# Balanced assignment in scaled shares, with VectorE's loop moved by one step

## What was changed

Round 1 is computed as before, in logarithms with maxima. Then ScalarE makes the shares, exp(la + 69), and rounds 2 to 20 work on them: a factor is the reciprocal of a sum, times the constant e^69 that keeps the shares scaled. The sums of every round are kept. After rounds 10 and 20 their logarithms are taken in one instruction each for rows and columns, added up over the rounds and subtracted from `la`; after round 10 the shares are made anew from `la`. VectorE's loop goes over steps 1 to 28, so it unrolls step 29 and no longer step 1. Two fills of constants and the first increments of some semaphores go from GpSimd to VectorE.

```diff
+            dve.wait_ge(shares_made, 1)
+            ch.link(V.tensor_reduce(cols_, by_expert(shares), X, ALU.add))
...
+            def subtract_logs(first, last):
+                dve.wait_ge(rows_logged, 1 if last == HALF else 2)
+                ch.link(V.tensor_reduce(rows_, row_logs[:, first + (first == 0):last, :].rearrange("p n t -> p t n"), X, ALU.add))
+                ch.link(V.tensor_tensor(la[:, :, :], la[:, :, :], per_head(rows_, E), ALU.subtract))
+                dve.wait_ge(cols_logged, 1 if last == HALF else 2)
+                ch.link(V.tensor_reduce(colm, col_logs[:, first:last, :].rearrange("p n e -> p e n"), X, ALU.add))
+                ch.link(V.tensor_tensor(la[:, :, :], la[:, :, :], over_tiles(colm), ALU.subtract))
+
+            for n in range(1, ROUNDS):
+                if n == HALF:
+                    subtract_logs(0, HALF)
+                    dve.wait_ge(shares_made, 2)
                 else:
-                    wait_act(r, n - 1, 4)
-                    ch.link(V.tensor_tensor(sd, sd, over_tiles(coll), ALU.subtract))
-                assert ch.n == after_shift(n)
-                ch.mark(V.tensor_reduce(colm, by_expert(sd), X, ALU.max))
-                wait_act(r, n, 1)
-                ch.mark(V.tensor_reduce(rows_, se, X, ALU.add))
-                wait_pe(r, n, 1)
-                ch.mark(V.tensor_reduce(cmx, psF[0][0:E, 0:P], X, ALU.max))
-                wait_act(r, n, 2)
-                ch.link(V.tensor_tensor(sd, sd, per_head(rowl, E), ALU.subtract))
-                wait_pe(r, n, 2)
-                ch.link(V.tensor_tensor(la[:, :, :], sd, over_tiles(psF[1][:, 0:E]), ALU.subtract))
...
+                    dve.wait_ge(cols_summed, n)
+                    ch.link(V.reciprocal(col_inv, col_sums(n - 1)))
+                    ch.link(V.scalar_tensor_tensor(shares, over_tiles(col_inv), SPREAD, shares, ALU.mult, ALU.mult))
+                ch.link(V.tensor_reduce(row_sums[:, n, :], shares, X, ALU.add))
+                ch.link(V.reciprocal(row_inv, row_sums[:, n, :]))
+                ch.link(V.scalar_tensor_tensor(shares, per_head(row_inv, E), SPREAD, shares, ALU.mult, ALU.mult))
+                ch.link(V.tensor_reduce(cols_, by_expert(shares), X, ALU.add))
+                assert ch.n == shares_at(n)
+            subtract_logs(HALF, ROUNDS)
...
+            def logs(first, last):
+                r = slice(first + (first == 0), last)
+                act.wait_ge(sk_dve, shares_at(last - 1) - 3)
+                A(row_logs[:, r, :], row_sums[:, r, :], ACT.Ln, scale=TOKENS / E / SPREAD).then_inc(rows_logged, 1)
+                act.wait_ge(cols_summed, last)
+                A(col_logs[:, first:last, :], psB[0][:, first * E:last * E].rearrange("p (n e) -> p n e", e=E), ACT.Ln, scale=E / TOKENS / SPREAD).then_inc(cols_logged, 1)
+
+            logs(0, HALF)
+            act.wait_ge(sk_dve, shares_at(HALF - 1) + SK_LOGS)
+            A(shares, la[:, :, :], ACT.Exp, bias=log_spread).then_inc(shares_made, 1)
+            logs(HALF, ROUNDS)
...
+            for n in range(ROUNDS):
+                pe.wait_ge(sk_dve, shares_at(n))
+                MM(col_sums(n), ones[:, :], cols_, start=True, stop=True).then_inc(cols_summed, 1)
...
-            pool.memset(ones[:, :], 1.0).then_inc(consts, 1)
-            pool.memset(state[:, :], 0.0).then_inc(consts, 1)
...
+            V.memset(ones[:, :], 1.0).then_inc(consts, 1)
+            V.memset(state[:, :], 0.0).then_inc(consts, 1)
...
             step(0, 0, True, True, False)
-            step(1, 1, True, True, True)
-            with dve.Fori(1, PAIRS) as i:
+            with dve.Fori(0, PAIRS - 1) as i:
                 for p in range(2):
-                    step(2 * i + p, p, True, True, True)
+                    step(2 * i + p + 1, 1 - p, True, True, True)
+            step(TILES - 3, 1, True, True, True)
             step(TILES - 2, 0, True, False, True)
```

More of the change, by code:

```diff
@@ L59 @@
 ROOT_MAGIC = 1597463007.0
+LOG_SPREAD = 69.0
+SPREAD = float(np.float32(np.exp(LOG_SPREAD)))
 NBETA, GAM, GTOT, MEAN = (8 * n for n in range(4))
@@ L313, in program @@
         pre_ps = psI
-        GROUP = ROUNDS
         V3 = lambda a: a.rearrange("p (t e) -> p t e", e=E)
@@ L322, in program @@
         al1, al2, e1, e2 = (oT[:, n * H:(n + 1) * H] for n in range(4))
+        shares = V3(yi[:, 0:TE])
         sd, se, pi = V3(xi[:, 0:TE]), V3(yi[:, 0:TE]), V3(state[:, 0:TE])
@@ L325, in program @@
         colm, cmx, cdiag, cols_, coll = r_s[:, 96:104], r_s[0:E, 104:105], r_s[0:E, 112:120], r_s[:, 120:128], r_s[:, 128:136]
+        row_sums = hid[:, 0:ROUNDS * TILES].rearrange("p (n t) -> p n t", t=TILES)
+        row_logs = o_s[:, 0:ROUNDS * TILES].rearrange("p (n t) -> p n t", t=TILES)
+        col_logs = qsg[:, 0:ROUNDS * E].rearrange("p (n e) -> p n e", e=E)
+        row_inv, col_inv = rowl, coll
+        log_spread = r_s[:, 136:137]
+        col_sums = lambda n: psB[0][:, n * E:(n + 1) * E]
         cand, hot, hot2, both = (V3(a[:, 0:TE]) for a in (u_s, qsg, o_s, gw))
@@ L350, in program @@
         sk_dve, sk_act, sk_pe = sem("sinkhorn_dve"), sem("sinkhorn_act"), sem("sinkhorn_pe")
+        spread_ready, shares_made, cols_summed, rows_logged, cols_logged = (sem(n) for n in ("spread_ready", "shares_made", "cols_summed", "rows_logged", "cols_logged"))
         rt_dve, rt_pe, hid_squared = sem("routing_dve"), sem("routing_pe"), sem("hid_squared")
@@ L393, in program, with shares_at @@
         alphaT = o_s[:, 0:2 * P].rearrange("p (n t) -> p n t", n=2)
-        SK_D, SK_A, SK_P = 9 * GROUP, 4 * GROUP, 3 * GROUP
-        def after_shift(n):
-            return 9 * n + 2
+        HALF = ROUNDS // 2
+        SK_D0, SK_ROUND, SK_LOGS = 9, 6, 4
+        def shares_at(n):
+            return SK_D0 + SK_ROUND * n + (SK_LOGS - 2 if n >= HALF else 0)
         def dve_decays(dve):
@@ L481, in dve_late @@
             dve.wait_ge(back_evac[BU_LG % 2], b_evac(TILES, BU_LG))
[L482 to L492, removed]
-                else:
-                    wait_act(r, n - 1, 4)
-                    ch.link(V.tensor_tensor(sd, sd, over_tiles(coll), ALU.subtract))
-                assert ch.n == after_shift(n)
-                ch.mark(V.tensor_reduce(colm, by_expert(sd), X, ALU.max))
-                wait_act(r, n, 1)
-                ch.mark(V.tensor_reduce(rows_, se, X, ALU.add))
-                wait_pe(r, n, 1)
-                ch.mark(V.tensor_reduce(cmx, psF[0][0:E, 0:P], X, ALU.max))
-                wait_act(r, n, 2)
-                ch.link(V.tensor_tensor(sd, sd, per_head(rowl, E), ALU.subtract))
-                wait_pe(r, n, 2)
-                ch.link(V.tensor_tensor(la[:, :, :], sd, over_tiles(psF[1][:, 0:E]), ALU.subtract))
[L506 to L515, removed]
@@ L516, in dve_late @@
-            assert ch.n == SK_D
+            ch = Chain(dve, sk_dve)
+            V.memset(log_spread, LOG_SPREAD).then_inc(spread_ready, 1)
+            ch.link(V.tensor_reduce(rowm, la[:, :, :], X, ALU.max))
+            ch.link(V.tensor_tensor(sd, la[:, :, :], per_head(rowm, E), ALU.subtract))
+            ch.mark(V.tensor_reduce(colm, by_expert(sd), X, ALU.max))
+            dve.wait_ge(sk_act, 1)
+            ch.mark(V.tensor_reduce(rows_, se, X, ALU.add))
+            dve.wait_ge(sk_pe, 1)
@@ new lines, in dve_late @@
+            ch.mark(V.tensor_reduce(cmx, psF[0][0:E, 0:P], X, ALU.max))
+            dve.wait_ge(sk_act, 2)
+            ch.link(V.tensor_tensor(sd, sd, per_head(rowl, E), ALU.subtract))
+            dve.wait_ge(sk_pe, 2)
+            ch.mark(V.tensor_tensor(la[:, :, :], sd, over_tiles(psF[1][:, 0:E]), ALU.subtract))
+            dve.wait_ge(shares_made, 1)
+            ch.link(V.tensor_reduce(cols_, by_expert(shares), X, ALU.add))
+            assert ch.n == SK_D0 - 1
+            ch.n += 1
+            dve.sem_inc(sk_dve, 1)
@@ L669, in act_late @@
             act.preload_act_table_set("natural_log_exp_and_others")
[L670 to L683, removed]
+            act.wait_ge(sk_dve, 2)
+            A(se, sd, ACT.Exp).then_inc(sk_act, 1)
+            act.wait_ge(sk_dve, 4)
+            A(rowl, rows_, ACT.Ln).then_inc(sk_act, 1)
+            act.wait_ge(sk_dve, 7)
+            act.wait_ge(spread_ready, 1)
+            A(shares, la[:, :, :], ACT.Exp, bias=log_spread).then_inc(shares_made, 1)
[7 more added lines that the diff above has]
+            act.wait_ge(sk_dve, shares_at(HALF - 1) + SK_LOGS)
+            A(shares, la[:, :, :], ACT.Exp, bias=log_spread).then_inc(shares_made, 1)
+            logs(HALF, ROUNDS)
+            act.wait_ge(sk_dve, shares_at(ROUNDS - 1) + SK_LOGS)
             A(pi, la[:, :, :], ACT.Exp).then_inc(sk_act, 1)
-            act.wait_ge(sk_act, SK_A * (ROUNDS // GROUP) + 1)
+            act.wait_ge(sk_act, 3)
             with nc.allow_non_contiguous_dma(reason="weights beside each row"):
@@ L748, in pe_late @@
             MM = nc.tensor.matmul
[L749 to L759, removed]
+            pe.wait_ge(sk_dve, 3)
```

(14 more changed lines are left out.)

## The program it belongs to

```python
def _sinkhorn(cost, n_iters=20, epsilon=0.05):
    la = cost / epsilon
    for _ in range(n_iters):
        la = la - logsumexp(la, axis=-1, keepdims=True)
        la = la - logsumexp(la, axis=-2, keepdims=True)
    return jnp.exp(la)
...
logits = xf @ gate_W.T            # xf: 4096 x 256, E = 8
pi = _sinkhorn(-logits)
_, top_idx = jax.lax.top_k(pi, 2)
...                               # y: the experts' outputs
for k in range(2):
    out = out + y[top_idx[:, k], n_ar] * pi[:, k:k + 1]
```

## Baseline

| what | before |
|---|---|
| time, median of 3 runs | 2452.66 us |
| profiled execution's own time | 2450.82 us |
| its span in the trace | 2449.0 us |
| mean granted TensorE clock, share of full | 0.953 |
| TensorE busy (matmul) | 2167.5 us, 89% |
| VectorE busy | 1810.2 us, 74% |
| ScalarE busy | 1076.7 us, 44% |
| stretch 1597 to 1698 us: VectorE / TensorE / ScalarE busy | 76.01 / 30.92 / 24.73 us |
| the same stretch: granted clock | 0.50 |

### Profiler output for the unedited kernel

The page is one execution under the profiler, slowest core; times in us unless marked ns, Lnnn a source line. Parts: engine busy times, 40 slices in busy tenths (PEclk is TensorE's granted clock), DMA queues, the critical chain, the costliest instruction groups (busy, mean ns, idle before and its releaser), DMA issues.

```text
span 2449.0 us, 51704 instructions
## 1 busy us (share of the span) xinstructions
PE 2167.5 (89%) x16283; PEld 1907.3 (78%) x16283; DVE 1810.2 (74%) x4317; ACT 1076.7 (44%) x2288; POOL 763.9 (31%) x1559
## 2 busy tenths in 40 slices
PE   4579999999999999999999998632599999999998
PEld 4468888888888888888888887521599999999887
DVE  6678887888888888888888787377666676666553
ACT  2334444444444444444444443221555555555442
POOL 0113332332333333323323333000234444434332
PEclk9789999999999999999999999855799999999999
DMA  5312212212122122122121221000345445445340
GB/s 189 104 33 48 42 36 48 41 36 52 37 43 48 36 46 42 36 49 41 36 54 35 44 46 25 7 7 2 135 158 175 154 162 182 148 155 175 123 129 18
DMA packets 307850, 182.26 MB, mean 74 GB/s; under 512 B 244716, under 2 KB 286064, under 8 KB 298512
## 3 DMA queue, kind: packets, MB, share of 16 engines
q1 hardware_dynamic: 255184, 149.21, 21.7%
q0 software_dynamic: 11280, 29.31, 4.2%
q10 hardware_dynamic: 41264, 2.51, 1.1%
HBM read 150.23 MB, written 32.51 MB: 75 GB/s over the span
## 4 chain that ended last, share of the span: by engine, by line
PE 43%; DVE 29%; issue 10%; DMA 6%; POOL 5%; ACT 3%; SPq 2%; POOLq 1%; DVEq 1%; ACTq 0%
PE ps_inva L744 9%; PE ps_invb L744 9%; PE ps_back L744 8%; PE ps_back L1984 4%; DMA xi<-xy_d 3%; PE ps_back L2001 3%; DVE state L1661 3%; DVE o_s L1682 2%; PE ps_front L1884 2%; DVE xi L1613 2%; DVE xi L1607 2%; DVE yi L1606 2%; DMA xy_d<-lane_x 2%; DVE yi L1612 1%; PE ps_back L1974 1%
## 5 line engine op out<-in xcount | busy, mean ns | idle before, releaser
L614 DVE TENSOR_TENSOR w_lo<-w_raw,w_hi 128x512 fp32r<-128x512 f32 x288 | 190.1, 688 | 3.9
L744 PE MATMUL ps_back<-w_hi,eh_hi 128*128 128x256 f32 x624 | 180.1, 289 | 3.2 <-DVE eh_lo L624 3.2
L744 PE MATMUL ps_back<-w_lo,eh_hi 128*128 128x256 f32 x624 | 176.5, 283 | 0.0
L744 PE MATMUL ps_back<-w_hi,eh_lo 128*128 128x256 f32 x624 | 176.4, 283 | 0.1
L698 ACT ACTIVATE w_hi<-w_raw 128x512 fp32r<-128x512 f32 x288 | 169.5, 626 | 0.0
L710 ACT ACTIVATE sact<-ps_inva 128x512 f32<-128x512 f32 (+1 forms) x96 | 49.8, 519 | 239.5 <-PE ps_inva L744 213.3
L1940 PE MATMUL ps_back<-state,kqT_t 128*128 128x128 f32 x1024 | 132.7, 282 | 24.0 <-DVE r_s L1641 22.7
L1940 PEld LDWEIGHTS ps_back<-state,kqT_t 128*128 128x128 f32 x1024 | 125.4, 193 | 32.5 <-DVE r_s L1641 26.5
L1283 ACT ACTIVATE v_s<-ps_front 128x512 f32<-128x512 f32 x64 | 38.1, 595 | 230.0 <-PE ps_front L744 230.0
L1283 ACT ACTIVATE g_s<-ps_front 128x512 f32<-128x512 f32 x64 | 38.3, 599 | 226.1 <-PE ps_front L744 214.8
L744 PE MATMUL ps_inva<-xT_hi,w_hi 128*128 128x512 f32 (+1 forms) x384 | 135.5, 353 | 1.9 <-DVE xT_lo L619 1.7
(11 more groups left out here) (385 smaller groups left out, 6743.0 us busy)
## 6 DMA issues: line engine op xcount, KB each, us to landing
w_raw<-L_ffn_W_gate_dram SPq DMA_DIRECT2D x24, 1024.0 KB
w_raw<-L_ffn_W_up_dram SPq DMA_DIRECT2D x24, 1024.0 KB
w_raw<-L_ffn_W_down_dram SPq DMA_DIRECT2D x24, 1024.0 KB
dT<-alphaT_d SPq DMA_DIRECT2D x32, 512.0 KB, 3.7
x_all<-L_attn_x_dram SPq DMA_DIRECT2D x4, 1024.0 KB, 10.0
hTr<-hT_d SPq DMA_DIRECT2D x32, 128.0 KB, 3.7
lt_d<-aP SPq DMA_DIRECT2D x256, 8.0 KB, 1.5
xi<-low_d SPq DMA_DIRECT2D x32, 128.0 KB
```

Source lines behind the costliest of these rows:

```text
L614: V.tensor_tensor(piece(w_lo[p], m).bitcast(F32R), piece(w_raw, m), piece(w_hi[p], m), ALU.subtract).then_inc(split[n], 1)
L744: ins = MM(out_, w[a].bitcast(F32R), x[b].bitcast(F32R), start=start and n == 0, stop=stop and n == 2)
```

## Timing with the edit

Run time went down by 2.3%.

The changed kernel took 2396.51 us (median of 4 runs, 2395.57 to 2400.71), beside 2452.85 us for the kernel before (median of 4, 2448.92 to 2456.12). The ratio is 0.9774, with a 95% interval of 0.9756 to 0.9793: 56.3 us less, where 32 were forecast.

A forecast was written before the change was run, and what follows sets the result against it. The assignment's serial chain was taken to bound its stage: 19 x (5.06 - 3.2) = 35 us saved, 2 to 3 us given back, loop and fills 0, net 32 us off; predicted 2420 us, range 2409 to 2428.

The forecast's parts named there:

- the assignment bounds its own stage: Balanced assignment, between last token tile and experts: nothing runs beside it, so every nanosecond of its chain sets the end.
- A round of 3.2 us: One of rounds 2 to 20 of the assignment: six VectorE operations and one product, 3.2 us instead of 5.06.
- the two reciprocals: VectorE in each assignment round: 0.3 us for 32 elements and 0.15 for 8, by proportion from 1.753 for 256.
- the logarithms and the end: Round 10's logarithms, sums, subtractions and one exponential, and the tail after round 20, give back 2 to 3 us.
- the jump costs VectorE 1.8 us: VectorE's loop in the kernel before: each jump costs 1.8 us, 22.9 us over 13 passes.
- the same wait would stand at the other boundary: VectorE's loop, jump one step earlier: same work in both steps, so same stall; 0 us, some 5 us doubt either way.
- up to 20 us more would go: VectorE's loop: if the stall fell into slack at the other boundary, up to 20 us more would go; held unlikely.
- The other side: VectorE jumps where TensorE and ScalarE do; code loads queue, 13 jumps cost 2.7 us more each, ending about 2456 us.
- the fills and increments on VectorE: Start of VectorE's work: the first constants are filled while it waits for the input, so 0 us.

## Afterwards

### Why the prediction was wrong

**The main cause.** The 56.3 us have two parts. In the traces the assignment is 30.3 us shorter, and what stands ahead of it 24.7 us. The assignment in shares with the old loop, alone, took 29.9 us off (2419.32 against 2449.17 us). The loop's part comes from where the body of VectorE's loop falls in its instruction stream: 40 instructions without work ahead of the loop of the kernel before, alone, took 20.1 us off (2429.09 us) and ended all 13 waits at the jump, where VectorE jumps from the end of a pass to the loop's start. These two add up to 50.0 us; the 6 us that are missing to 56.3 are no more than the intervals of such differences, some 6 us to either side. Both together, with the loop still over its old steps, gave 2398.82 us where the changed kernel has 2396.51. And the changed kernel with 93 instructions without work ahead of its loop took 2423.44 us: its waits at the jump were back, though the loop was over the new steps. So it is the place and not the step boundary that counts.

**That the assignment bounds its own stage and every nanosecond of it is on the path: right.** It became 30.3 us shorter, and the stretch behind it kept its length (752.0 and 751.7 us).

**A round of 3.2 us: close.** It takes 3.37 us, where the forecast's terms add up to 3.16. The terms that were mis-sized are the two reciprocals, put at 0.15 and 0.3 us by proportion from a row of 256 elements: they take 0.21 us for 8 and 0.35 us for 32, and 0.64 us together from start to start. 19 x (5.06 - 3.37) = 32.1 us; the 30.3 us measured leave 1.8 us for the logarithms and the end (forecast: 2 to 3), of which the logarithms of round 10 are 1.1. The forecast was 32 net.

**That the jump costs VectorE 1.8 us and 22.9 us over 13 passes: right,** and it was all on the path. A pass became 1.94 us shorter when it went.

**That the same wait would stand at the other boundary, 0 us with 5 us of doubt: wrong. This is the step that failed.** The wait was gone, and the part ahead of the assignment became 24.7 us shorter. The step argued from the work of the two steps, which is the same, and took the wait for the price of a jump. It is the price of loading instructions again. The trace of before shows five packets of 8192 bytes in each pass of VectorE's loop, one of them at the jump, and the wait there ends 1.4 to 1.6 us after that packet; the trace of after shows no packet in the loop. With 423 instructions ahead of the loop (the kernel before, and the changed one with 93 put in) or 316 (loop over the new steps, the fourteen instructions on GpSimd) the body is loaded again in every pass. With 330 (the changed kernel) or 463 (40 put in, loop over the old steps) it is not. More instructions are not better as such, for 316 and 423 are bad and 330 and 463 are good. Nor do the steps decide: 423 is bad with the loop over either, and a good place gives the gain with either.

The prediction held it for unlikely that up to 20 us more would go because the wait fell into slack. That is near the measured size, but it is another cause: the wait is not hidden behind other work, it does not arise.

The Trainium skill, page "Runtime: NRT & Kernel Launch", section "Instruction fetch mechanics", says that an engine's instruction memory is refilled in blocks of 16 KiB, 256 instructions, with two such blocks on most engines, and that a taken branch whose target lies outside them has to wait for a load. The traces agree on the wait: 1.73 us at such a jump. On the size of a block the measurement decides otherwise for VectorE: each packet holds 8192 bytes. In the run with 316 instructions ahead (the loop moved, the fourteen instructions left on GpSimd) they start at about the 10th, 133rd and 263rd instruction of the body, some 128 apart; with 423 ahead at about the 32nd, 148th and 287th, 116 and 139 apart, 128 in the mean. By blocks of 256 a body of 316 would lie across three blocks at only about 60 of 256 places next to each other; 423 and 316 are 107 apart there, so they could not both be bad. By blocks of 128 all runs fit. With 423 ahead the first block ends at about the body's 33rd instruction, so with 316 at its 12th, with 330 at its 126th and with 463 at its 121st. The body then lies across four blocks in the first two cases, where it is loaded again, and across three in the others, where it is not. That three stay and four do not is inferred from these four counts of instructions and the packets; no run searched for the edges.

**The other side, that jumps at the same boundary would queue and cost 2.7 us more each: it did not happen.** A loss of that kind came with another cause. With the loop moved and the fourteen instructions left on GpSimd the kernel took 2505.19 us, 56 us more than before, and a pass lasted 4.0 us longer (93.79 against 89.80 us). The reason is the place again: a second wait of 2.5 us stands behind the first, as the packet that starts one instruction behind the jump has to land first, and TensorE's granted clock falls from 1.00 to 0.50 behind each of these jumps.

**That the fills and increments on VectorE are worth 0 us: wrong.** As work they are hidden, for VectorE waits for the input until 9.6 us. As fourteen instructions ahead of the loop they are worth 78 us: with them back on GpSimd the changed kernel took 2474.49 instead of 2396.51 us, and 13 passes of 93.75 instead of 87.85 us make 77 us of that.

### What to carry to other kernels

- Where an engine waits on "issue" at the start of every pass of a loop, and the instruction packets in the profile exceed what the program's length explains, the loop is loaded anew in each pass. Count the instructions ahead of it: a few dozen without work, placed where the engine waits anyway, test this in one run, and may cure it.
- An edit that only adds or takes instructions ahead of a long loop can move the time by 1 to 3 per cent (here 20 to 78 us) through the loop's place. Two kernels are compared fairly only when that is looked at, or else a good change is dropped and a bad one kept.
- A jump's wait weighs by what comes right behind it: the same 1.7 us stood alone at one place and was followed by 2.5 us at another.

### What the runs showed of the hardware

- VectorE's loop of 316 or 317 instructions was loaded again in each pass with 316 or 423 instructions ahead of it (92 to 94 packets on queue 14), and not with 330 or 463 (27 to 29 packets).
- A wait at such a jump is 1.7 to 2.1 us. With 316 instructions ahead of the loop, where the next packet starts one instruction behind the jump, a second of 2.2 to 2.7 us follows. Both end 1.1 to 1.7 us after an instruction packet does.
- With the loop moved alone, TensorE was idle for 4.0 to 4.5 us at each of 13 jumps, and each time the granted clock fell from 1.00 (2.4 GHz) to 0.50 (1.2 GHz). Waits of 1.6 to 1.9 us in the kernel before left it at 1.00. In the changed kernel with 93 instructions put in, it fell at two of 13 jumps, where TensorE had been idle for 1.95 and 2.00 us, and with the assignment alone at one, after 1.81 us.
- VectorE's reciprocal takes 0.208 us for 8 elements a partition out of PSUM, 0.353 us for 32 and 1.753 us for 256, where a multiplication of 256 takes 0.42 to 0.43 us.
